# Router logits, dispatch transfers and the second relu of a four-layer mixed kernel

### What does this kernel compute?

```python
# first mixture: router and experts
logits = jnp.einsum('bsd,de->bse', x, gate_w) + gate_b
probs = jax.nn.softmax(logits, axis=-1)
top_probs, top_idx = jax.lax.top_k(probs, 2)
top_probs = top_probs / jnp.sum(top_probs, axis=-1, keepdims=True)
dispatch = jnp.sum(jax.nn.one_hot(top_idx, n_experts, dtype=x.dtype) * top_probs[..., None], axis=-2)
hidden = jax.nn.silu(jnp.einsum('bsd,edh->bseh', x, w1)) * jnp.einsum('bsd,edh->bseh', x, w2)
expert_out = jnp.einsum('bseh,eho->bseo', hidden, w3)
return jnp.einsum('bseo,bse->bso', expert_out, dispatch)
...
# second mixture (the last layer), w one softmax weight per row of 16 and expert
h = jax.nn.relu(_bn(jnp.einsum('bfd,edh->bfeh', x, W1) + b1, g1, be1, m1, v1))
h = jax.nn.relu(_bn(jnp.einsum('bfeh,ehk->bfek', h, W2) + b2, g2, be2, m2, v2))
y = jnp.einsum('bfeh,ehd->bfed', h, Wo) + bo
return jnp.einsum('bfed,fe->bfd', y, w)
```

### What was edited?

Three places change. In the router, one matmul a token block multiplies both weight parts side by side (32 columns), each quarter's logits come right behind its own transposes, the bias matmul is dropped, and VectorE adds the bias and the two parts with two more operations per half. In SyncE's program, the broadcast of experts 1 to 3 goes behind the row writes of chunks 1 to 3; the broadcasts of experts 4 to 11 no longer wait for those writes, and the writes of chunks 4 to 7 and the last broadcast of chunk 0 follow. In the tail, ScalarE's relu2 goes to PSUM banks 6 and 7 in place of four SBUF tiles, VectorE reads it there, and ScalarE waits until `relw` of two pairs earlier is done.

```diff
@@ SyncE
             spread(0, 0, 1).then_inc(S("dsp_first"), 16)
-            spread(0, 1, 4).then_inc(S("dsp_in0"), 16)
             for c in range(1, 4):
                 sp.wait_ge(S("dT_sb"), c + 1)
                 sp.dma_start(dsp_rows[c], dT[:, c * BANK:(c + 1) * BANK]).then_inc(S("rows_out0"), 16)
+            spread(0, 1, 4).then_inc(S("dsp_in0"), 16)
+            for j in (1, 2):
+                spread(0, 4 * j, 4 * j + 4).then_inc(S(f"dsp_in{j}"), 16)
+            for c in range(4, 8):
+                sp.wait_ge(S("dT_sb"), c + 1)
+                sp.dma_start(dsp_rows[c], dT[:, c * BANK:(c + 1) * BANK]).then_inc(S("rows_out1"), 16)
+            sp.wait_ge(S("rows_out1"), 64)
+            spread(0, 12, 16).then_inc(S("dsp_in3"), 16)
             sp.wait_ge(S("rows_out0"), 48)
-            for k in range(CHUNKS):
+            for k in range(1, CHUNKS):
                 for j in range(4):
-                    if k == 0 and j == 3:
-                        for c in range(4, 8):
-                            sp.wait_ge(S("dT_sb"), c + 1)
-                            sp.dma_start(dsp_rows[c], dT[:, c * BANK:(c + 1) * BANK]).then_inc(S("rows_out1"), 16)
-                        sp.wait_ge(S("rows_out1"), 64)
-                    if k:
-                        sp.wait_ge(S("prod_sb"), (k - 1) * NE + 4 * j + 4)
-                    if k or j:
-                        spread(k, 4 * j, 4 * j + 4).then_inc(S(f"dsp_in{j}"), 16)
+                    sp.wait_ge(S("prod_sb"), (k - 1) * NE + 4 * j + 4)
+                    spread(k, 4 * j, 4 * j + 4).then_inc(S(f"dsp_in{j}"), 16)
@@ TensorE, the router
-                if not r:
-                    mm(PS[4 + h][:, 0:16 * NE], ident, K["gate_b"].unsqueeze(1).to_broadcast([P, 16, NE]), start=True, stop=False)
                 for n in range(8):
                     pe.wait_ge(S("yS_sb"), 2 * quarter + n // 4 + 1)
-                    for l in range(2):
-                        ins = mm(cols(PS[4 + h], 8 * r + n, NE), cols(yS, 8 * quarter + n, P), gw_hl[:, l, :],
-                                 start=False, stop=(r == 1 and n == 7 and l == 1))
+                    ins = mm(cols(PS[4 + h], 8 * r + n, 2 * NE), cols(yS, 8 * quarter + n, P), gw_hl.rearrange("p l e -> p (l e)"),
+                             start=True, stop=True)
...
                 turn_quarter(0, quarter)
-                if quarter:
-                    logits(quarter - 1)
-            logits(NK - 1)
+                logits(quarter)
@@ VectorE, the router
-                logit = PS[4 + h][:, 0:16 * NE].rearrange("p (n e) -> p n e", e=NE)
+                both = PS[4 + h].rearrange("p (n l e) -> p n l e", l=2, e=NE)
+                TT(lg[:, g], both[:, :, 1], row(K["gate_b"]), ALU.add).then_inc(S("dve_wrote"), 1)
+                dve.wait_ge(S("dve_wrote"), step())
+                TT(lg[:, g], lg[:, g], both[:, :, 0], ALU.add).then_inc(S("dve_wrote"), 1)
+                dve.wait_ge(S("dve_wrote"), step())
+                logit = lg[:, g]
@@ ScalarE, the tail
-                act.activation(relu2[q][:, :], PS[2 + q % 2][:, :], ACT.Relu, bias=sh2[:, q:q + 1], scale=sc2[:, q:q + 1])\
-                    .then_inc(S("relu2_sb"), 1)
+                if isinstance(n, int) and n < 2:
+                    act.wait_ge(S("wsp_sb"), 2)
+                else:
+                    act.wait_ge(S("relw_sb"), n - 1)
+                act.activation(PS[6 + q % 2][:, :], PS[2 + q % 2][:, :], ACT.Relu, bias=sh2[:, q:q + 1], scale=sc2[:, q:q + 1])\
+                    .then_inc(S("relu2_ps"), 1)
@@ VectorE, the tail
-                    dve.wait_ge(S("relu2_sb"), NPAIR * i + q + 1)
-                    TT(relw[q].rearrange("p (b n) -> p b n", b=2), relu2[q].rearrange("p (b n) -> p b n", b=2),
+                    dve.wait_ge(S("relu2_ps"), NPAIR * i + q + 1)
+                    TT(relw[q].rearrange("p (b n) -> p b n", b=2), PS[6 + q % 2].rearrange("p (b n) -> p b n", b=2),
                        wsp[:, q, :].unsqueeze(1).to_broadcast([P, 2, 2 * P]), ALU.mult).then_inc(S("relw_sb"), 1)
```

More of the change, by code:

```diff
@@ L246, in build @@
         V1h, V1l = (at(n, [P, NPAIR, P], BASE + 10 * BIG + o, F32R) for n, o in (("V1h", 6144), ("V1l", 0)))
-        relu1, relu2, relw = four("relu1_", 4), four("relu2_", 5), four("relw", 6)
+        relu1, relw = four("relu1_", 4), four("relw", 6)
         relwh, relwl = four("relwh", 0, F32R), four("relwl", 1, F32R)
@@ L703, in second @@
                 if not (isinstance(n, int) and n < 2):
-                    pe.wait_ge(S("relu2_sb"), n - 1)
+                    pe.wait_ge(S("relu2_ps"), n - 1)
                 mm(PS[2 + q % 2][:, :], cols(K["w2"], q, P), relu1[q][:, :], start=True, stop=True).then_inc(S("l2_ps"), 1)
@@ L1339, in _ @@
                 dve.wait_ge(S("wsp_ps"), 2 * h + 2)
-                dve.tensor_copy(wsp[:, 2 * h:2 * h + 2, :], PS[6 + h][:, :].rearrange("p (q n) -> p q n", q=2)).then_inc(S("dve_wrote"), 1)
-                dve.wait_ge(S("dve_wrote"), step())
+                dve.tensor_copy(wsp[:, 2 * h:2 * h + 2, :], PS[6 + h][:, :].rearrange("p (q n) -> p q n", q=2)).then_inc(S("wsp_sb"), 1)
+            dve.wait_ge(S("wsp_sb"), 2)
             dve.wait_ge(S("wsp_ps"), NPAIR + 1)
```

### What does the profiler show before the change?

One profiled execution on the slowest core, in us unless ns is written; L12 is line 12 of the kernel. 1 busy time (PEld: TensorE's weight loads), 2 busy tenths in 40 slices (PEclk: granted clock), 3 DMA queues, 4 the chain that ended last, 5 costly groups with the idle time before them and its releaser, 6 DMA issues.

```text
span 560.4 us, 7722 instructions
## 1 busy us (share of the span) xinstructions
PE 481.0 (86%) x2209; PEld 373.8 (67%) x2209; DVE 391.0 (70%) x650; ACT 304.4 (54%) x550; POOL 295.5 (53%) x220
## 2 busy tenths in 40 slices
PE   5886999955748979999999999997779967998985
PEld 3752899733538846787788877875679866455553
DVE  3143227558485759898988989889776685878683
ACT  3113122302514268777877778776457755767672
POOL 2102596403113029898988989889550022566563
PEclk9698999996765599999999999999579979899998
DMA  7992400230000068553544535420000000000000
GB/s 262 426 259 49 82 0 2 54 41 0 0 0 1 3 241 290 175 213 150 220 154 164 211 150 222 152 75 0 1 0 1 1 1 0 0 20 9 19 9 19
DMA packets 18516, 51.50 MB, mean 92 GB/s; under 512 B 4416, under 2 KB 13248, under 8 KB 14016
## 3 DMA queue, kind: packets, MB, share of 16 engines
q1 hardware_dynamic: 18208, 50.20, 27.0%
q10 hardware_dynamic: 288, 1.05, 0.5%
HBM read 47.31 MB, written 1.31 MB: 87 GB/s over the span
## 4 chain that ended last, share of the span: by engine, by line
issue 29%; PE 28%; DVE 16%; POOL 16%; ACT 4%; DMA 4%; POOLq 1%; SPq 1%; DVEq 1%; ACTq 0%
PE ps L430 9%; POOL relwl L1470 6%; POOL hidl L1426 6%; DVE hid L1244 4%; POOL small L1412 3%; PE ps L515 2%; PE ps L633 2%; PE ps L500 2%; DVE xc L1098 1%; DVE small L1104 1%; PE ps L624 1%; DVE xc L1111 1%; DVE small L1096 1%; ACT hidh L883 1%; DMA dsp<-dsp_rows 1%
## 5 line engine op out<-in xcount | busy, mean ns | idle before, releaser
L1426 POOL TENSOR_TENSOR hidl<-hid,hidh 128x512 fp32r<-128x512 f32 x128 | 166.2, 1301 | 49.5 <-ACT hidh L883 41.2
L1237 DVE TENSOR_TENSOR prod<-dsp,ps 128x512 f32<-128x512 f32 x128 | 88.0, 687 | 23.5 <-PE ps L535 8.9
L883 ACT ACTIVATE hidh<-hid 128x512 fp32r<-128x512 f32 x128 | 80.9, 633 | 42.0 <-DVE hid L1244 41.5
L1244 DVE TENSOR_TENSOR hid<-prod,ps 128x512 f32<-128x512 f32 x128 | 86.9, 680 | 0.0
L1412 POOL TENSOR_TENSOR small<-small 128x8 f32<-128x8 f32 x16 | 29.6, 1849 | 101.9 <-DVE small L1106 101.9
L865 ACT ACTIVATE ps<-ps 128x512 f32<-128x512 f32 x128 | 74.3, 581 | 0.0
L1470 POOL TENSOR_TENSOR relwl<-relw,relwh 128x512 fp32r<-128x512 f32 x32 | 46.8, 1461 | 40.0 <-DVE relwh L1359 40.0
L561 PE MATMUL ps<-hidh,W3hl 128*128 128x512 f32 x128 | 51.3, 401 | 4.1 <-POOL hidl L1426 1.7
L530 PE MATMUL ps<-yS,W1h 128*128 (+1 forms) x128 | 52.1, 407 | 1.3 <-ACT dT L877 0.7
L534 PE MATMUL ps<-yS,W2h 128*128 (+1 forms) x128 | 50.4, 394 | 0.6 <-DVE prod L1237 0.6
L561 PE MATMUL ps<-hidl,W3hl 128*128 128x512 f32 x128 | 50.4, 394 | 0.0
(11 more groups left out here) (235 smaller groups left out, 945.2 us busy)
## 6 DMA issues: line engine op xcount, KB each, us to landing
dsp<-dsp_rows SPq DMA_DIRECT2D x31, 1024.0 KB, 4.7
band_w<-in_band SPq DMA_DIRECT2D x1, 3584.0 KB, 20.6
band_w<-in_band SPq DMA_DIRECT2D x1, 2560.0 KB, 12.5
band_w<-in_band SPq DMA_DIRECT2D x1, 1536.0 KB, 6.9
late<-in_late SPq DMA_DIRECT2D x1, 1209.5 KB, 25.2
xR<-in_x ACTq DMA_DIRECT2D x2, 512.0 KB, 5.2
w1raw<-in_L_ffn_w SPq DMA_DIRECT2D x2, 512.0 KB, 27.8
w2raw<-in_L_ffn_w SPq DMA_DIRECT2D x2, 512.0 KB, 12.4
```

The lines of the kernel that those rows point to most:

```text
L883: act.activation(hidh[e % 4][:, :], hid[e % 4][:, :], ACT.Copy).then_inc(S("hidh_sb"), 1)
L1237: TT(prod[e % 2][:, :], dsp[e // 4][:, e % 4, :], PS[2 + e % 2][:, :], ALU.mult).then_inc(S("prod_sb"), 1)
L1244: TT(hid[e % 4][:, :], prod[e % 2][:, :], PS[4 + e % 2][:, :], ALU.mult).then_inc(S("hid_sb"), 1)
L1426: TT(hidl[e % 4][:, :], hid[e % 4][:, :], hidh[e % 4][:, :].bitcast(F32), ALU.subtract).then_inc(S("hidl_sb"), 1)
```

### How long did it take before?

| what | value |
|---|---|
| median of 3 runs | 564.38 us (563.21 to 565.21) |
| the profiled execution | 562.2 us, its span 560.4 us |
| busy in the span: PE, DVE, ACT, POOL | 481.0, 391.0, 304.4, 295.5 us |
| first product of a weight tile and `prod` (L1237) starts | 200.44 us |
| GpSimd's `relwl` (L1470), first of one round of the tail to first of the next | 516.88 to 526.44 us |
| TensorE busy in the tail, 520 to 530 us and 530 to 540 us | 9.20 us, 9.19 us |
| granted TensorE clock there | 1.00 |

### What was expected?

Router and tail, both on the path to the end, were taken to decide the time: 564.4 - 6.5 (router and broadcast) - 8.5 (tail) = 549.4 us; predicted 549.5 us, range 541 to 557.

### Faster or slower?

Change in run time: -2.8%.

| what | before | after |
|---|---|---|
| median | 563.95 us (563.21 to 565.21, 4 runs) | 548.52 us (547.07 to 549.21, 4 runs) |
| ratio of the times | | 0.9724, 95% interval 0.9702 to 0.9747 |
| span of the profiled execution | 560.4 us | 545.3 us |
| busy: PE, DVE, ACT, POOL | 481.0, 391.0, 304.4, 295.5 us | 471.4, 375.8, 302.3, 287.2 us |
| last logit matmul ends | 191.63 us | 183.66 us |

The span fell by 15.1 us. The first `relwl` starts 5.9 us earlier, which is what is left there of the router's gain; the stretch behind it is 9.2 us shorter, which is the tail's part.

What follows compares the result with a forecast made beforehand.

Steps and rivals of the forecast that it cites:

- Tail, the mechanism: Tail: VectorE's relw product and GpSimd exclude each other with all operands in SBUF; relu2 in PSUM leaves 1.71 us a pair.
- Tail, the sum that met the round: Tail: product 0.69, copy 0.43 and GpSimd 1.28 sum to 2.40 us a pair; the 9.56 us round is 2.39 a pair.
- Tail, its size: Tail: TensorE is next limit, 9.2 of 10 us busy; gain at least 6 us in 76, counted as 8.5 us.
- Router, the logits: Router: halved matmuls and earlier quarters bring last logits 7 to 8 us earlier, first weights about 6 to 7 us.
- Router, the transfers: Expert loop: next wait is the broadcast of experts 4 to 7, freed from row writes but behind that of 1 to 3.
- Router, its size: Router and the expert loop's broadcast wait together: 6.5 us gained.
- The strongest way to end slower: Tail: product still excludes GpSimd, relu2's two buffers cost 6 us, router's gain lost: 570 us; chance of slower 0.03.

### Why was the prediction right?

The predicted time was 549.5 us and the measured one 548.52 us, in the range of 541 to 557. The main cause of the outcome is the tail, the last layer with its 8 rounds of 4 pairs of experts: with relu2 moved to PSUM and nothing else changed the kernel took 553.86 us against 563.61. The second is the router of the first mixture: with its logits alone the kernel took 556.58 us. The new order of SyncE's transfers is no source of the gain: alone it took 565.49 us. The product of the two ratios that gained, 0.983 * 0.9879 = 0.971, is that of the whole change, 0.9724 (0.9702 to 0.9747), within its interval. That the forecast came within 1 us is in part luck: the tail was forecast slightly too small (8.5 us; its stretch fell by 9.2), the router slightly too large for what arrived at the tail (6.5 us; 5.9).

- **Tail, the mechanism: right.** The step was that VectorE's product (relu2 times the weight, both in SBUF) and GpSimd's subtraction shut each other out, and that 0.69 + 0.43 + 1.28 = 2.40 us of product, copy and subtraction made up the pair of 2.39 us. With the product's other input, the weight, in PSUM and relu2 left in SBUF, the kernel took 553.77 us, as with relu2 in PSUM. The product's mean fell from 907 to 686 ns while ScalarE's relu2 stayed at 781 ns. So it is neither ScalarE's write nor relu2's place, but that the product has one input outside SBUF.
- The Trainium skill says so in "SBUF — State Buffer", section "Who interferes with whom": "A DVE instruction with two SBUF inputs contends with a GpSimd instruction that reads SBUF". The traces agree: the product that started inside GpSimd's instruction took 1.32 us before, and 0.69 us with one input in PSUM.
- **Tail, the sum that met the round.** That the sum meets the round to a hundredth is in part chance, as two things offset each other. Rows of the kernel before:

```profile
518.92 1.27 POOL L1470 TENSOR_TENSOR relwl<-relw,relwh 128x512 fp32r<-128x512 f32 x1 [0.36 <-DVE relwh L1359]
...
520.75 0.68 DVE L1356 TENSOR_TENSOR relw<-relu,wsp 128x512 f32<-128x512 f32 x1
...
524.26 0.69 DVE L1356 TENSOR_TENSOR relw<-relu,wsp 128x512 f32<-128x512 f32 x1
524.34 1.74 POOL L1470 TENSOR_TENSOR relwl<-relw,relwh 128x512 fp32r<-128x512 f32 x1 [1.09 <-DVE relwh L1359]
...
524.98 1.37 DVE L1359 CAST relwh<-relw 128x512 fp32r<-128x512 f32 x1
```

Between 520.19 and 520.75 us none of the three ran. On the other side, an instruction that was held ended about 0.15 us sooner behind the other than its own time: GpSimd's 1.13 us behind the product (alone 1.28), the copy 0.27 us behind GpSimd (alone 0.43).

- **Tail, its size: slightly low.** 8.5 us was forecast. The stretch from the first subtraction to the end fell by 9.2 us, and the part alone gained 9.8 us. The forecast took TensorE's 9.2 us busy in 10 as the next limit with an allowance for modelled ends. The round is now 8.26 us in place of 9.56, with TensorE busy 10.00 of 10 us. So TensorE is the next limit, as forecast, and 9.2 of 10 was an upper view of its work: by it, the round could have fallen to 0.92 * 9.56 = 8.80 us only.
- **Tail, what the step left out.** It counted the rounded copy at its undisturbed 0.43 us. The copy, whose operands never moved, gained more than the product: 844 to 448 ns. Where it started inside a GpSimd instruction that the product had pushed late, it took 1.37 us (the last of the rows above); in the looser round it mostly starts when GpSimd is done (at 503.91 us, where the subtraction of 502.63 us ends).
- **Router, the logits: right.** The last logits were to stand 7 to 8 us earlier; they ended at 183.66 us in place of 191.63, 8.0 us. VectorE's two halves were to run back to back; the second starts without idle time at 185.75 us. The first weights were to come 6 to 7 us earlier; the first copy of the dispatch weights starts at 186.94 in place of 194.43 us, 7.5 us, and the first product at 193.15 in place of 200.44 us, 7.3 us.
- **Router, why the first weights come early.** The step looked at VectorE's second half. The first half's weights waited elsewhere, in TensorE's program order. Rows of the kernel before, then after:

```profile
188.53 0.42 DVE L1222 TENSOR_TENSOR dd<-oh,small 128x256 f32<-128x256 f32 x1
...
193.34 3.59 PE L543 MATMUL ps<-early,dd 128*16 128x128 f32 x16
```

```profile
185.40 0.42 DVE L1226 TENSOR_TENSOR dd<-oh,small 128x256 f32<-128x256 f32 x1
...
185.88 3.58 PE L538 MATMUL ps<-early,dd 128*16 128x128 f32 x16 [0.34 <-DVE dd L1226]
```

Before, VectorE had the first half's weights (`dd`) ready at 188.95 us, but TensorE still had the last logits and four expert matmuls ahead of their transposes, which started at 193.34. After, the transposes start as soon as the weights are there.

- **Router, which part of it pays.** The prediction gave credit to the halving and to the earlier start of each quarter. With one matmul a block at the old place the kernel took 555.89 us against 562.93, as much gained as with both. With two matmuls a block at the new place it took 562.53 us, no gain clear of the noise. So the halving is what pays, and the new place adds nothing to it. In the trace of the second the expert loop was still done 2.6 us earlier than before, and the attention behind it took 2.0 us longer. The bias matmuls are dropped in both kernels, and no run shows their share.
- The Trainium skill states in "TensorE: Matmul & The Clock Gate", section "LDWEIGHTS (loading the stationary operand)", that a weight load's time goes with the stationary operand's columns. The traces agree: with 128 stationary columns the load took 333 ns, with 16 and with 32 moving columns alike, and with 16 stationary columns 0.13 us at the same clock (at 192.91 us in the kernel before). One matmul of 32 moving columns cost 1.89 / 8 = 0.24 us against 7.19 / 32 = 0.22 us for one of 16. So the second part of the gate weights rides along for nearly nothing.
- **Router, the transfers: this step failed.** The prediction said that the loop's next wait would be that for the broadcast of experts 4 to 7, freed by the new order. In the changed kernel expert 4 doesn't wait for it. But it doesn't with the old order either: with the logits alone, expert 4 starts 14.5 us behind the first copy of the dispatch weights, and with the new order as well 14.6 us. In between, either expert 1 waits for its broadcast (new order, 3.53 us) or expert 2 for TensorE, which is held up by the second dispatch transposes (old order, 1.89 us). In the kernel before, the broadcast ended expert 4's wait 14.0 us behind the first copy (208.39 - 194.43). By these distances the old order's broadcast is just early enough, as TensorE's transposes hold the loop slightly longer.
- **Router, its size.** 6.5 us was forecast; expert 4 came 6.8 us earlier, and the logits alone gained 7.0 us. By the first subtraction of the tail the changed kernel was only 5.9 us ahead. Most of the rest goes in the attention: from the layernorm behind the expert loop to the one behind the attention it took 62.2 us, before 61.5 us. Granted clocks of the same ten microseconds at the attention's start (each stretch counted from the same instruction; columns: stretch, us, busy of PE, PEld, DVE, ACT, POOL with their instructions, granted clock, DMA share, GB/s), before and after:

```profile
407.00:417.00 10.00, 7.88 (x42) 7.17 (x41) 9.08 (x21) 5.46 (x10) 6.72 (x15) 0.76 0.00 0
```

```profile
400.20:410.20 10.00, 9.23 (x43) 8.45 (x42) 8.36 (x20) 5.19 (x8) 6.74 (x15) 0.59 0.00 0
```

TensorE did about the same instructions (42 and 43) at a mean clock of 0.76 before and 0.59 after: the rise from 1.2 to 2.4 GHz came later against the work. This loss is not shown to belong to the router's change. With only relu2 moved and the router as before, the same stretch took 62.2 us too, at a clock of 0.57 in the same ten microseconds; with only the router's logits changed it took 61.6 us, at 0.75. Each of these is a single execution. What sets the moment of the rise stays open, and that it costs the 0.7 us is read from the traces and was not tried by a run.

- **The strongest way to end slower** was that the product would go on excluding GpSimd, with ScalarE waiting for its two PSUM buffers. In the profile ScalarE's relu2 waits for TensorE's product only, not for a buffer, and the exclusion is gone.

### What carries over to other kernels?

Where VectorE and GpSimd share a loop, list which VectorE instructions have all their operands in SBUF, and add their durations to GpSimd's: if the sum comes near the round, one input moved to PSUM can take an instruction out of it, and for a product of two tiles either input will do. Where TensorE multiplies the same stationary block by two narrow matrices, put them side by side and let a slower but idle engine add the halves. Before transfers are put in another order, find out what the consumer waits for once the rest of the change is in; here the wait that the new order was meant to shorten had gone without it.

### What did the runs show of the hardware?

- A product of 128 x 512 float32 on VectorE took 1.32 us when it started 0.51 us into a GpSimd instruction of 1.28 us, and 0.69 us with either input in PSUM. The price is paid on both sides: GpSimd's subtraction took up to 1.75 us in the kernel before, where VectorE had started first, and 1.26 to 1.29 us in every pair once the product had left.
- A longer wait for a transfer can cost again after it is over. With SyncE's order alone, expert 1 waited 4.53 us for its broadcast, where it had waited 1.18, and came 2.7 us later (all measured from the last sum of squares ahead of the router). By expert 4 only 1.2 us of that were left. But TensorE had run out of work behind the wait (busy 1.68 of 4 us), its granted clock was 0.50 in the next 4 us, where the kernel before had 1.00, and the next products waited for TensorE: expert 6 came 3.1 us later than before. The kernel lost 1.9 us between the medians.
- The stretch of the attention, which no edit touches, took between 61.5 and 63.4 us in the traces: 61.5 in the kernel before, 61.6 with the router's logits alone, 62.2 in the changed kernel and also with only relu2 moved, 63.4 with two logit matmuls at the new place. Where it was 61.5 to 61.6 us the mean granted clock of the ten microseconds shown above was 0.75 to 0.76, and where it was 62.2 us 0.57 to 0.59; where it was 63.4 us the clock was 0.64 there and 0.66 in the ten microseconds behind them, where the kernel before had 0.83. So a gain of 1 to 2 us upstream can't be judged from the total of one execution.
